# Result arithmetic of an expert group moved between the dependent steps of the moments chain

### What does this kernel compute?

```python
def expert(W1, B1, G, Bt, W2, B2, rsc):
    hh = xr @ W1 + B1                                        # 128 -> 256
    hh = jax.nn.gelu(_ln(hh, G, Bt), approximate=False)      # layer norm over 256
    return (hh @ W2 + B2) * rsc + xr                         # 256 -> 128
...
sel = (the output of the one chosen expert of each token)
moe = sel * jnp.sum(wts, axis=-1, keepdims=True)
return _ln(x + moe.reshape(b, s, d), n2_g, n2_b)             # layer norm over 128
```

### Which lines change?

The residual, the sum and the sum's statistics of group k-3 become a generator, `results`. It hands out one of its 12 instructions at each of the first 12 steps of the chain of VectorE's step k, between a step's instruction and the wait for it. The chain now stands behind the statistics of `ph` of group k alone, and the second set of moments in it is that of group k-4, whose statistics were taken in the step before. The loop has one more step.

```diff
--- before.py
+++ after.py
@@ -1455,7 +1455,7 @@
             "plan_ready", "par_done", "par_ready", "scattered",
             *(f"xb_loaded{i}" for i in range(XB)), "x_turned", "xT_ready", "h_done", "h_chain", "st_ready", "hn_ready",
             "h_turned", "gl_ready", "y_done", "y_ready", "y_out0", "y_out1", "y_out2",
-            "yg_loaded0", "yg_loaded1", "yg_loaded2", "weight_chain", "z_chain", "padded", "py_read", "yn_ready", "yp_ready", "x_written", "x_shifted")))
+            "yg_loaded0", "yg_loaded1", "yg_loaded2", "weight_chain", "sum_formed", "sum_stats", "h_stats", "padded", "py_read", "yn_ready", "yp_ready", "x_written", "x_shifted")))
         block = c.enter_context(nc.Block())
         SCATTERS = 16 * tiles
 
@@ -1767,44 +1767,63 @@
             ch.end()
             v.wait_ge(s["par_ready"], 1)
 
-            zch = Chain(v, s["z_chain"], 2)
-            hch = Chain(v, s["h_chain"], 1 + MOMENT_STEPS + RSQRT_STEPS)
-            for k in range(n2 + 3):
+            def results(j):
+
+                if j >= YB:
+                    v.wait_ge(s[f"y_out{j % YB}"], 16 * Q * (j // YB))
+                v.wait_ge(s["y_done"], j + 1)
+                for q in range(Q):
+                    m = v.scalar_tensor_tensor(zt[:, q, :], py[:, q, :], par[:, 4, j * Q + q:j * Q + q + 1],
+                                               xb[j % XB][:, q, 0:D], ALU.mult, ALU.add)
+                    if q == Q - 1:
+                        m.then_inc(s["py_read"], 1)
+                    yield
+                v.wait_ge(s["py_read"], j + 1)
+                for q in range(Q):
+                    m = v.scalar_tensor_tensor(yb[j % YB][:, q, 0:D], zt[:, q, :], xb[j % XB][:, q, D + 1:D + 2],
+                                               xb[j % XB][:, q, 0:D], ALU.mult, ALU.add)
+                    if q == Q - 1:
+                        m.then_inc(s["sum_formed"], 1)
+                    yield
+                v.wait_ge(s["sum_formed"], j + 1)
+                for q in range(Q):
+                    m = v.bn_stats(st[:, Q + q, :], yb[j % YB][:, q, 0:D])
+                    if q == Q - 1:
+                        m.then_inc(s["sum_stats"], 1)
+                    yield
+
+            hch = Chain(v, s["h_chain"], MOMENT_STEPS + RSQRT_STEPS)
+            for k in range(n2 + 4):
                 hch.begin(k)
-                j = k - 3
-                if j >= 0:
-                    zch.begin(j)
-                    if j >= YB:
-                        v.wait_ge(s[f"y_out{j % YB}"], 16 * Q * (j // YB))
-                    v.wait_ge(s["y_done"], j + 1)
-                    for q in range(Q):
-                        m = v.scalar_tensor_tensor(zt[:, q, :], py[:, q, :], par[:, 4, j * Q + q:j * Q + q + 1],
-                                                   xb[j % XB][:, q, 0:D], ALU.mult, ALU.add)
-                    m.then_inc(s["py_read"], 1)
-                    v.wait_ge(s["py_read"], j + 1)
-                    for q in range(Q):
-                        m = v.scalar_tensor_tensor(yb[j % YB][:, q, 0:D], zt[:, q, :], xb[j % XB][:, q, D + 1:D + 2],
-                                                   xb[j % XB][:, q, 0:D], ALU.mult, ALU.add)
-                    zch.step(m)
-                    for q in range(Q):
-                        m = v.bn_stats(st[:, Q + q, :], yb[j % YB][:, q, 0:D])
+                i, j = k - 4, k - 3
+                between = results(j) if 0 <= j < n2 else iter(())
                 if k < n2:
                     for q in range(Q):
                         if q % 2 == 0:
                             v.wait_ge(s["h_done"], (k * Q + q) // 2 + 1)
                         m = v.bn_stats(st[:, q, :], ph[k % 2][:, q, :])
-                hch.step(m)
-                both_moments(v, hch.step, [st[:, :, i:i + 1] for i in range(6)], mean[:], var[:], tt[:], ((F, slice(0, Q)), (D, slice(Q, 2 * Q))))
+                    m.then_inc(s["h_stats"], 1)
+                    v.wait_ge(s["h_stats"], k + 1)
+                else:
+                    v.wait_ge(s["st_ready"], n2)
+                    v.wait_ge(s["y_ready"], i)
+                if i >= 0:
+                    v.wait_ge(s["sum_stats"], i + 1)
+
+                def step(ins):
+                    hch.step(ins, between)
+
+                both_moments(v, step, [st[:, :, f:f + 1] for f in range(6)], mean[:], var[:], tt[:], ((F, slice(0, Q)), (D, slice(Q, 2 * Q))))
                 r = rstd[k % 2]
-                rsqrt(v, hch.step, r[:], var[:], tt[:])
+                rsqrt(v, step, r[:], var[:], tt[:])
                 if k < n2:
                     v.scalar_tensor_tensor(nmr[k % 2][:], mean[:, 0:Q, :], -1.0, r[:, 0:Q, :], ALU.mult, ALU.mult).then_inc(s["st_ready"], 1)
-                if j >= 0:
-                    v.tensor_copy(yb[j % YB][:, :, D:D + 1], r[:, Q:2 * Q, :])
-                    zch.step(v.scalar_tensor_tensor(yb[j % YB][:, :, D + 1:D + 2], mean[:, Q:2 * Q, :], -1.0, r[:, Q:2 * Q, :],
-                                                    ALU.mult, ALU.mult))
-                    zch.end()
-                    v.sem_inc(s["y_ready"], 1)
+                if i >= 0:
+                    v.tensor_copy(yb[i % YB][:, :, D:D + 1], r[:, Q:2 * Q, :])
+                    v.scalar_tensor_tensor(yb[i % YB][:, :, D + 1:D + 2], mean[:, Q:2 * Q, :], -1.0, r[:, Q:2 * Q, :],
+                                           ALU.mult, ALU.mult).then_inc(s["y_ready"], 1)
+                for _ in between:
+                    pass
                 hch.end()
 
             v.wait_ge(s["x_shifted"], n1)
```

### What did one profiled run look like?

The page is one execution under the profiler, slowest core; times in us unless marked ns, Lnnn a source line. Parts: engine busy times, 40 slices in busy tenths (PEclk is TensorE's granted clock), DMA queues, the critical chain, the costliest instruction groups (busy, mean ns, idle before and its releaser), DMA issues. The chain is left out here.

```text
span 3694.1 us, 65889 instructions
## 1 busy us (share of the span) xinstructions
PE 3130.7 (85%) x18091; PEld 2231.8 (60%) x18091; DVE 2726.3 (74%) x7413; ACT 1801.1 (49%) x3859; POOL 463.1 (13%) x600
## 2 busy tenths in 40 slices
PE   4999999898999999799999757926659999995591
PEld 3666666555666666577777544615447777765361
DVE  5777777676777777688888666869968888868495
ACT  2343333353333333477777624533327777763363
POOL 0000000000000000100100062400010000104341
PEclk8999999999999999799999857957879999995695
DMA  4333333102333333111111112120001111101223
GB/s 127 114 110 110 115 109 116 31 0 76 111 115 109 116 108 106 23 23 22 23 23 23 35 47 56 51 55 0 0 17 24 22 22 22 24 17 57 54 59 105
DMA packets 192134, 219.73 MB, mean 59 GB/s; under 512 B 36395, under 2 KB 118003, under 8 KB 191987
## 3 DMA queue, kind: packets, MB, share of 16 engines
q1 hardware_dynamic: 177058, 197.36, 18.8%
q0 software_dynamic: 12800, 19.31, 1.7%
q10 hardware_dynamic: 2128, 1.37, 0.2%
HBM read 165.53 MB, written 26.15 MB: 52 GB/s over the span
## 5 line engine op out<-in xcount | busy, mean ns | idle before, releaser
L467 ACT ACTIVATE silu_f<-pg_f 128x512 f32<-128x512 f32 x512 | 306.2, 598 | 728.0 <-PE pg_f L402 727.4
L493 DVE TENSOR_TENSOR gated_f<-silu_f,pu_f 128x512 f32<-128x512 f32 x512 | 350.9, 685 | 278.4 <-PE pu_f L402 191.1
L451 PE MATMUL po_f<-hid_f,wd 128*128 128x512 f32 x1024 | 523.9, 593 | 2.1 <-DVE hid_f L501 1.9
L1300 DVE TENSOR_REDUCE nmax_g2a<-p_g2a 128x2 f32<-128x512 f32 x512 | 341.5, 688 | 75.1 <-PE p_g2a L1088 74.3
L1300 DVE TENSOR_REDUCE nmax_g1a<-p_g1a 128x2 f32<-128x512 f32 x512 | 341.2, 688 | 74.3 <-PE p_g1a L1088 73.5
L501 DVE TENSOR_TENSOR hid_f<-gated_f,wide_f 128x512 f32<-128x512 f32 x512 | 353.9, 691 | 43.3 <-DVE biased_f L550 7.7
L400 PE MATMUL pg_f<-xTh_f,wgh 128*128 128x512 f32 x512 | 367.6, 718 | 0.0
L1229 ACT ACTIVATE probs_g2a<-p_g2a 128x512 f32<-128x512 f32 x512 | 290.2, 608 | 88.3 <-PE p_g2a L1078 87.8
L1229 ACT ACTIVATE probs_g1a<-p_g1a 128x512 f32<-128x512 f32 x512 | 290.1, 608 | 87.3 <-PE p_g1a L1078 87.0
L1078 PE MATMUL p_g2a<-qD_g2a,kT_g2a 128*128 128x512 f32 x512 | 237.0, 464 | 0.7 <-ACT probs_g2a L1229 0.6
L1078 PE MATMUL p_g1a<-qD_g1a,kT_g1a 128*128 128x512 f32 x512 | 236.7, 463 | 0.7 <-ACT probs_g1a L1229 0.6
(11 more groups left out here) (507 smaller groups left out, 6687.3 us busy)
## 6 DMA issues: line engine op xcount, KB each, us to landing
wide_f<-wrow_f SPq DMA_DIRECT2D x1024, 128.0 KB, 2.9
qD_g1a<-qT_g1a SPq DMA_DIRECT2D x256, 48.0 KB
qD_g2a<-qT_g2a SPq DMA_DIRECT2D x256, 48.0 KB
xb_g1e<-moe_sorted SPq DMA_DIRECT2D x72, 66.0 KB, 1.9
xb_g2e<-moe_sorted SPq DMA_DIRECT2D x72, 66.0 KB, 1.9
yg_g1e<-moe_result SPq DMA_DIRECT2D x8, 520.0 KB, 4.0
yg_g2e<-moe_result SPq DMA_DIRECT2D x8, 520.0 KB, 3.9
out_dram<-X SPq DMA_DIRECT2D x1, 4096.0 KB, 15.9
```

The lines of the kernel that those rows point to most:

```text
L451: pe.matmul(po[:], K.wd[:, p, :], hid[p % HB][:], start=(p == 0), stop=(p == pairs - 1)).then_inc(s["down_done"], 1)
L467: act.activation(silu[p % 2][:], pg[p % 2][:], ACT.Silu).then_inc(s["silu_done"], 1)
L493: v.tensor_tensor(gated[p % 2][:], silu[p % 2][:], pu[p % 2][:], ALU.mult).then_inc(s["gated_done"], 1)
L1300: v.tensor_reduce(nmax[:, :, h], p1[h % 2][:], AX.X, ALU.max, negate=True).then_inc(s["nmax_done"], 1)
```

### What were the times without the change?

| | |
|---|---|
| time, median of 3 runs | 3695.02 us (3691.69 to 3699.05) |
| the profiled execution: time, and its span | 3695.9 us, 3694.1 us |
| granted TensorE clock over the span | 0.906 |
| busy: PE (matmul) | 3130.7 us, 85% |
| busy: DVE (VectorE) | 2726.3 us, 74% |
| busy: ACT (ScalarE) | 1801.1 us, 49% |
| busy: POOL (GpSimd) | 463.1 us, 13% |
| second matmuls `py`, first to last start, loop g1e | 2258.9 to 2403.0 us |
| second matmuls `py`, first to last start, loop g2e | 3479.6 to 3623.5 us |

### What was expected?

VectorE and TensorE were taken to bind together, at 8.32 us a group. 30 x 1.7 = 51 us plus about 2 us a loop gave +55 us: 3749 us, between 3730 and 3772.

### What happened to the run time?

Run time went up by 3.3%.

| | before | after |
|---|---|---|
| time, median (lowest to highest) | 3693.98 us (3691.69 to 3699.05) | 3819.27 us (3808.30 to 3824.97) |
| ratio, 95% interval | | 1.0332 (1.0319 to 1.0344) |
| profiled execution: time, span | 3695.9 us, 3694.1 us | 3824.97 us, 3823.2 us |
| granted TensorE clock over the span | 0.906 | 0.888 |
| busy PE, DVE, ACT | 3130.7, 2726.3, 1801.1 us | 3212.9, 2691.4, 1802.8 us |

The change made the kernel 3.3% slower, by 125 us. The stretch of second matmuls grew by 58 us in g1e (144.1 to 202.3) and by 66 us in g2e (143.9 to 209.6). Elsewhere the time hardly changed: from the last second matmul of g1e to the first of g2e it is 1076.6 us before and 1077.2 us after, and from the last one of g2e to the end of the span 70.6 us and 73.6 us.

The account below looks back on a forecast made before the run.

Parts of the forecast that it names:

- TensorE's clock: In the loops, longer idle stretches of TensorE could lower its granted clock, costing far more; no size or chance given.
- The loop that the change closes: Second matmul waits for residuals' reading of `py`: starts about 3.0 us after `first`'s end, period about 10.0 us, +1.7 us.
- What the stall costs at full clock: 30 steps over both loops at +1.7 us: 51 us, plus drain about 2 us a loop: +55 us in all.
- The way to the other side: If residuals' reads still precede `second`'s need, TensorE alone binds; 0.24 us a group come back, 3687 us; faster 0.04.
- The extra step at the end of a loop: The extra drain step of each loop adds about 2 us a loop.

### Why was the prediction right about the stall and wrong in the size?

The prediction said that the kernel would become slower, 3749 us (3730 to 3772). It took 3819 us. The step that failed is the price of TensorE's clock, left out of the sum; the stall that the sum did hold came out nearly as forecast.

- **The loop that the change closes: right, to about a tenth of a us.** The reading of the single buffer `py` now stands on VectorE behind the statistics of `ph`, hence behind the first matmul of the same step; the second matmul must wait for that reading, and the next first matmul stands behind the second. The forecast was that the second matmul starts 3.0 us behind the end of the first, and that a group takes 10.0 us. The trace has 2.89 us, of which TensorE waits 2.02 us, and 9.95 us instead of 8.32 us. The parts of the 3.0 us hold as well: 0.83 us for the last statistics (forecast 0.85), 1.82 us from there to the end of the last residual (1.9), and 0.24 us until TensorE starts (0.2, an estimate).
- **What the stall costs at full clock: about right.** Forecast were 55 us, 51 for the stall and 4 for one more step at the end of each loop. With TensorE kept busy during the stall by 14 useless transposes a group, which held the granted clock at 1.00, the changed kernel took 3740.97 us against 3692.91 us of the kernel before, 48 us more.
- **TensorE's clock: the step that failed.** The prediction named a falling clock as a risk that would cost far more, gave it neither a price nor a chance, and put it at nothing in the sum. It costs more than the stall: 78 us, the 3819.27 us of the change less the 3740.97 us with the stall filled. In the trace of the change a few groups run with a wait of 2.02 us each at a granted clock of 1.00; then stretches at 0.50 (1.2 GHz) follow, where four second matmuls take 1.22 us instead of 0.71 us, and a group takes up to 15.2 us. From the transposes of the hidden rows at 3546.95 to those 14 groups later at 3729.43 the mean group is 13.03 us, so 14 x (13.03 - 9.95) = 43 us of the second loop are lost to the clock; the first has 36 us by the same sum (2267.40 to 2442.62), together 79 us, which agrees with the 78 us of the runs. The trace of the kernel before showed 1.00 in the middle of the loop only beside a TensorE that waited 0.24 us a group, and it held the price of the lower level: behind its one long wait in g2e, 4.22 us at the end of the loop, the second matmuls take 1.22 us too. That price belonged in the sum with a weight.
- The Trainium skill, "TensorE: Matmul & The Clock Gate", section "A second HAM failure mode: psum-queue depth-cycling", tells of a kernel whose TensorE idles briefly but often between groups of matmuls, and whose clock then swings between its two levels. The trace of the change agrees: waits of 2.02 us in groups of 9.95 us, and windows from 1.00 to 0.50 and back.
- **The idle time is the cause of both parts.** A wait of 1.93 us put on TensorE in the same place of the kernel before, with VectorE's work as it was, gave 3808.36 us, 115 us above the 3692.91 us of that kernel; the change lies 126 us above it, and what makes up the other 11 us is known only in part. The changed kernel with only the four residual instructions put back ahead of the statistics of `ph` took 3685.94 us, ratio to the kernel before 0.9982 (0.9972 to 0.9992).
- **The way to the other side: right in kind, too small.** The prediction held that at most 0.24 us a group were to be won where the stall is avoided. With the residuals put back the group takes 7.86 us and not 8.32 us, so TensorE's own work is shorter than the 8.08 us assumed, and the wait cost more here than the 0.24 us of idle time in its row: without it, the transposes of the hidden rows start 0.54 us after the last first matmul of the group has started, while that one (0.70 us) still runs; with it they start 0.94 us after. The net gain is small all the same, 7 us: the kernel before had itself run the first steady groups of each loop at 7.87 us, and from the last second matmul to the end the program takes 74.1 us instead of 70.6 us.
- **The extra step at the end of a loop: about right.** The prediction put 2 us a loop on it; from the last second matmul of the second loop to the end of the program the changed kernel takes 3.0 us longer. For the first loop no run shows it apart.

The main cause of the outcome: four instructions that read a single PSUM buffer were moved behind a result of the engine that waits for that buffer. The wait of 2.02 us a group, with the extra step of each loop, costs 48 us at full clock, and the clock that falls because of the wait 78 us.

### What carries over to other kernels?

Before work of one engine is moved to fill its gaps, look which semaphores that work releases: the instruction that frees a single buffer should run as early as its input allows, and the rest can fill the gaps. Here the change gained 0.2% with the freeing reads kept early, and cost 3.3% with them moved between the steps of the chain. Where TensorE is nearly always busy at full clock, price a new periodic wait at both levels of the clock, not at its own length alone: here the clock made 2.6 times the cost out of it (126 us instead of 48 us).

### What did the runs show of the hardware?

Adding work made the kernel faster: 14 transposes a group, 1.69 us of TensorE, in a wait that stayed as long as before, kept the granted clock at 1.00 and took 78 us off the changed kernel. In the same program without them the clock swung between its levels several times in one loop; a wait of about 1.2 us a group was left at the lower level, and full clock came back for up to four groups at a time.
